# A vision tower's attention: the stack of queries and keys of a pair of images loaded in nine transfers instead of eighteen

**Profiler page.** The page is one execution under the profiler, slowest core; times in us unless marked ns, Lnnn a source line. Parts: engine busy times, 40 slices in busy tenths (PEclk is TensorE's granted clock), DMA queues, the critical chain, the costliest instruction groups (busy, mean ns, idle before and its releaser), DMA issues.

```text
span 6844.0 us, 206963 instructions
## 1 busy us (share of the span) xinstructions
PE 6347.3 (93%) x61394; PEld 5071.4 (74%) x61394; DVE 5544.4 (81%) x18001; ACT 4421.5 (65%) x9012; POOL 2350.4 (34%) x2063
## 2 busy tenths in 40 slices
PE   8899999998999999899999998999999806999989
PEld 8877777776777777677777776777777605888855
DVE  1288888887888887788888887888887797888855
ACT  2277777765777776577777765777776502555555
POOL 0022222263222223522222263222223584444432
PEclk9999999999999999999999999999999957999989
DMA  7644444302444441044444302444441000000002
GB/s 252 225 133 130 129 130 129 92 0 82 130 130 130 129 130 32 11 134 130 130 129 130 101 0 80 130 130 130 129 128 35 14 0 0 0 0 0 0 14 64
DMA packets 561048, 616.86 MB, mean 90 GB/s; under 512 B 85972, under 2 KB 511056, under 8 KB 560912
## 3 DMA queue, kind: packets, MB, share of 16 engines
q1 hardware_dynamic: 560914, 615.28, 30.2%
HBM read 394.28 MB, written 220.60 MB: 90 GB/s over the span
## 4 chain that ended last, share of the span: by engine, by line
PE 87%; DVE 4%; ACT 4%; issue 3%; DMA 0%; POOL 0%; SPq 0%; DVEq 0%; ACTq 0%; POOLq 0%
PE ps L1472 14%; PE ps L1447 13%; PE ps L1487 13%; PE ps L1624 6%; PE ps L1380 4%; PE ps L1513 4%; PE ps L1633 3%; PE ps L1528 3%; PE ps L1419 3%; PE ps L1412 3%; PE ps L1414 3%; ACT U L1253 2%; PE ps L1771 2%; PE ps L1676 2%; PE ps L1689 2%
## 5 line engine op out<-in xcount | busy, mean ns | idle before, releaser
L1178 ACT ACTIVATE U<-ps 99x396 f32<-99x396 f32 x4096 | 1992.7, 500 | 746.8 <-PE ps L1472 696.1
L728 DVE TENSOR_REDUCE mx<-ps 99x2 f32<-99x394 f32 x4096 | 2207.8, 563 | 236.6 <-PE ps L1447 206.3
L509 POOL TENSOR_TENSOR rstd<-ve,half 99x4 f32<-99x4 f32 x704 | 720.8, 1024 | 3514.0 <-DVE ve L699 2759.9
L1447 PE MATMUL ps<-QK 96*99 96x198 f32 x8192 | 1575.1, 284 | 13.5 <-DMA QK<-parts_d 9.6
L1472 PE MATMUL ps<-QK 112*99 112x198 f32 x8192 | 1572.3, 284 | 5.5 <-ACT QK L1168 3.7
L1447 PEld LDWEIGHTS ps<-QK 96*99 96x99 f32 x8192 | 1057.7, 167 | 337.7 <-issue 211.5
L1472 PEld LDWEIGHTS ps<-QK 112*99 112x99 f32 x8192 | 1039.9, 166 | 285.3 <-issue 125.4
L1487 PE MATMUL ps<-U 99*32 99x198 f32 (+1 forms) x16384 | 954.0, 338 | 0.5
L1487 PEld LDWEIGHTS ps<-U 99*32 99x32 f32 (+1 forms) x16384 | 392.0, 109 | 215.5 <-ACT U L1178 2.0
L1633 PE MATMUL ps<-w,U 128*99 128x128 f32 x4096 | 489.4, 273 | 0.0
L1633 PEld LDWEIGHTS ps<-w,U 128*99 128x99 f32 x4096 | 456.8, 166 | 1.2 <-issue 0.7
(11 more groups left out here) (175 smaller groups left out, 11075.9 us busy)
## 6 DMA issues: line engine op xcount, KB each, us to landing
parts_d<-parts SPq DMA_DIRECT2D x256, 792.0 KB, 3.3
QK<-parts_d SPq DMA_DIRECT2D x1536, 99.0 KB, 2.2
QK<-parts_d SPq DMA_DIRECT2D x3072, 49.5 KB, 2.1
U<-in_patches SPq DMA_DIRECT2D x128, 588.0 KB, 4.5
out_h<-H SPq DMA_DIRECT2D x128, 96.0 KB, 1.8
w<-in_fc_w SPq DMA_DIRECT2D x8, 128.0 KB
wqkv<-in_qkv_w SPq DMA_DIRECT2D x4, 192.0 KB
wc<-in_conv_w SPq DMA_DIRECT2D x1, 384.0 KB
```

The source lines that it names most:

```text
L509: nc.gpsimd.tensor_tensor(rstd[:, b, :], ve[:, b, :], half[:, :], ALU.pow).then_inc(s_pw, 1)
L728: nc.vector.reduce_max(mx[:, qt, 2 * t:2 * t + 2], bank(S_BANK + u % 2, TT, W2).rearrange("p (e m) -> p e m", e=2)[:, :, 0:VT], AX.X).then ...
L1178: nc.scalar.activation(PT[:, v, :], bank(T_BANK + v % 2, TT, W2), ACT.Exp, scale=SCALE).then_inc(probs_ready, 1)
L1447: last = nc.tensor.matmul(ps[0:TT, S_BANK + u % 2, e * NT:(e + 1) * NT], QK[0:96, b, t, 0, jj * NT + qt * TT:jj * NT + (qt + 1) * TT], QK[ ...
```

**Starting point.**

- median of 3 runs: 6848.75 us (6844.96 to 6854.31)
- profiled execution, its own time: 6845.76 us
- its span in the profile: 6844.0 us
- TensorE (PE) busy: 6347.3 us, 93%
- VectorE (DVE) busy: 5544.4 us, 81%
- ScalarE (ACT) busy: 4421.5 us, 65%
- chain that ended last: PE: 87%
- DMA queue q1: 560914 packets, 615.28 MB, 30.2% of 16 engines
- mean granted TensorE clock: 0.964

**Reference program.**

```python
for i in range(DEPTH):                                   # 4 layers
    y = layernorm(h, ln1_w[i], ln1_b[i])
    qkv = (y @ qkv_w[i] + qkv_b[i]).reshape(B, NTOK, 3, HEADS, hd)
    qkv = qkv.transpose(2, 0, 3, 1, 4)
    q, k, v = (qkv[0], qkv[1], qkv[2])
    attn = jax.nn.softmax(jnp.einsum('bhnd,bhmd->bhnm', q, k) * scale, axis=-1)
    o = jnp.einsum('bhnm,bhmd->bhnd', attn, v)
    o = o.transpose(0, 2, 1, 3).reshape(B, NTOK, DIM)
    h = h + (o @ proj_w[i] + proj_b[i])
    y = layernorm(h, ln2_w[i], ln2_b[i])
    y = jax.nn.gelu(y @ fc1_w[i] + fc1_b[i], approximate=False)
    h = h + (y @ fc2_w[i] + fc2_b[i])
```

**Change tried.** The nine transfers of a pair now span both images (rows of 396 elements instead of 198), so there are nine a pair instead of eighteen of half the size. They wait for the transposed scores of both images of the pair two before, where the first image's transfers waited for those of the first image alone. One counter a buffer replaces two. `PARTS0` is the starting value of a counter, and moves with the value that it is compared with; nothing else depends on it.

```diff
-    PARTS0 = START - 40
+    PARTS0 = START - 32
@@
-        stack_in = [counter(f"stack_in{i}") for i in range(4)]
+        stack_in = [counter(f"stack_in{i}") for i in range(2)]
@@
                 def store_parts(gp, b):
                     sp.wait_ge(q_low, START + gp + 1)
                     sp.wait_ge(k_low, START + gp + 1)
-                    for jj in range(2):
-                        sp.wait_ge(stack_in[2 * b + jj], START + 72 * (gp - b))
+                    sp.wait_ge(stack_in[b], START + 72 * (gp - b))
                     sp.dma_start(parts_d[b], parts[:, :, :].bitcast(f32)).then_inc(parts_out, 16)
 
-                def load_stack(gp, b, jj):
+                def load_stack(gp, b):
 
 
-                    sp.wait_ge(scoresT_ready, START - 24 + 16 * gp + 8 * jj)
-                    if jj == 0:
-                        sp.wait_ge(parts_out, PARTS0 + 16 + 16 * gp)
-                    own = slice(jj * NT, (jj + 1) * NT)
+                    sp.wait_ge(scoresT_ready, START - 16 + 16 * gp)
+                    sp.wait_ge(parts_out, PARTS0 + 16 + 16 * gp)
                     heads2 = parts_d[b].rearrange("(t r) k n -> r t k n", t=4)
                     heads1 = parts_d[b].rearrange("(t e d) k n -> e d t k n", t=4, e=2)
                     for x, (qpart, kpart) in enumerate(((0, 2), (0, 3), (1, 2))):
                         row = 2 * HD * x
-                        sp.dma_start(QK[row:row + 2 * HD, b, :, 0, own].bitcast(f32),
-                                     heads2[:, :, qpart, own]).then_inc(stack_in[2 * b + jj], 16)
+                        sp.dma_start(QK[row:row + 2 * HD, b, :, 0, :].bitcast(f32),
+                                     heads2[:, :, qpart, :]).then_inc(stack_in[b], 16)
                         for e in range(2):
-                            sp.dma_start(QK[row + HD * e:row + HD * (e + 1), b, :, 1 + e, own].bitcast(f32),
-                                         heads1[e][:, :, kpart, own]).then_inc(stack_in[2 * b + jj], 16)
+                            sp.dma_start(QK[row + HD * e:row + HD * (e + 1), b, :, 1 + e, :].bitcast(f32),
+                                         heads1[e][:, :, kpart, :]).then_inc(stack_in[b], 16)
                 with sp.Fori(0, NPAIR // 2) as r:
                     for b in (0, 1):
                         gp = L * NPAIR + 2 * r + b
                         store_parts(gp, b)
-                        for jj in (0, 1):
-                            load_stack(gp, b, jj)
+                        load_stack(gp, b)
@@
                     if u == 0:
-                        pe.wait_ge(stack_in[2 * b + jj], stack_landed(gp, b))
+                        pe.wait_ge(stack_in[b], stack_landed(gp, b))
```

**Forecast.** The prediction took TensorE's gapless matmuls to bound the attention: zero change in the steady stretch, and up to 4 us lost at four layer starts with about as much given back. It expected 6849 us, between 6838 and 6868 us.

**After the run.** The kernel now needs 7.9% more time.

The changed kernel took 7372.39 us, median of 4 runs (7367.83 to 7426.98), against 6847.84 us before. The ratio is 1.0785, 95% interval 1.0741 to 1.0828: 525 us slower. The profiled execution took 7367.83 us, with a span of 7366.0 us and a mean granted clock of 0.941 (0.964 before).

What follows compares the result with a forecast made beforehand.

Steps and rivals of the forecast that it cites:

- TensorE bounds the attention, and transfers matter only if a stack lands late: Attention of four layers: matmuls without gaps, 15.7 us a pair; TensorE idled only 9.6 us, four times, for these transfers.
- Starting the first image's transfers at the later point leaves room: Steady stretch: all nine transfers wait for the later point; slack before the scores shrinks from some 8.5 to some 2 us.
- The issues keep their pace, 0.43 us each: SyncE's queue: nine issues took 2038.05 to 2042.12 us; at that pace the stack is there at about 2044.0 us.
- A whole stack of 1188 KB moves at the store's 240 GB/s and lands within 7.2 us of the release: Stack loads: 5.0 us for the bytes plus 2.2 us landing, there at 2045.2 us, 0.8 us before the scores.
- The starts of the four layers cost up to 4 us, and as much is given back: Layer starts: first stack up to 1 us later each; second pair's store some 4 us earlier gives about as much back.
- The strongest way to slower: bound by bytes at the old pace (594 KB in 4.07 us), 2.3 us late, 7420 us: Stack loads: 8.1 us, landing at 2048.4 us, late in each of some 250 pairs; any slower outcome had chance 0.15.
- The chance of 0.15 for slower: Whole kernel: chance of slower, beside 0.77 for within 0.2% and 0.08 for faster by over 0.2%.

**Why the prediction was wrong.**

The forecast was 6849 us, between 6838 and 6868 us, that is no change; measured were 7372.39 us.

The main cause: the nine full transfers must all land in the 8.2 us between the release of the stack (the end of the last transposed scores that read the buffer's old contents) and the first scores, and as they are shaped, three into 32 partitions and six into 16 partitions, one group of 32 after another, they took 9.4 us. That is a stop of TensorE of some 1.3 us in each of 252 pairs (346 us of waits). The granted clock then fell from a mean of 0.964 to 0.941, and the same matmuls took 189 us more. With the six transfers of 16 partitions spread over 32 partitions each, their count, bytes, length of rows and order of issue unchanged, though not the order in which they read their rows, the kernel took 6858.42 us instead of 7372.39 us (6847.84 us before).

Point by point:

- *TensorE bounds the attention, and transfers matter only if a stack lands late.* Right, and the profile before shows it: 600.00 us busy in 600 us.
- *Starting the first image's transfers at the later point leaves room.* Right for transfers of the size of before. With that alone in the kernel before, it took 6846.37 us, ratio 1.0002; its first nine have all landed 5.7 us after the first of them is issued (the last is issued 3.65 us after the first and lands 2.1 us later).
- *The issues keep their pace, 0.43 us each.* Right: nine took 4.1 us in the changed kernel too.
- *A whole stack of 1188 KB moves at the store's 240 GB/s and lands within 7.2 us of the release.* This is the step that failed. The store reads all 128 partitions in one transfer; the loads write 32 or 16. Measured, the stack took 9.4 us, 2.2 us more than the sum allowed, and the slack was 0.8 us by that sum. Before, this limit was hidden: each burst was 594 KB, issued over 4.1 us, with its DMA engines busy for 0.38 to 0.40 of the stretch (2031.7 to 2037.9 and 2038.1 to 2044.1 us), so the landing of 2.2 us said nothing of how transfers of twice the size would queue up. Taken to be 2.2 us still, it came out at 4.4 to 4.7 us, and 5.7 us for the last.
- *The starts of the four layers cost up to 4 us, and as much is given back.* Too small, though it weighs little: the longest waits for a stack, one at each start of a layer, add up to 20.4 us in the changed kernel (5.3, 4.8, 5.1 and 5.2 us), 10.8 us more than the 9.6 us before.
- *The strongest way to slower: bound by bytes at the old pace (594 KB in 4.07 us), 2.3 us late, 7420 us.* The measured time is near it by luck, as the mechanism was not the one given. The rate of before was set by the issues and not by the bytes: when the same 1188 KB with the same rows of 1584 bytes was written to 64 partitions a transfer, the kernel took 6941 us (partitions 0 to 63) and 6875 us (32 to 95). And the lateness was 1.3 us a pair, not 2.3; the rest of the loss came from the clock, a term that the prediction did not have. The chance of 0.15 for slower was too small for a slack of 0.8 us out of 8 that rested on the rate of another transfer.

What shows that it is where a transfer writes: in the table, the stack is the median time from the first issue to the last landing, and the waits are those of TensorE before the scores, both between 1900 and 2500 us. In the kernels with nine transfers a pair, TensorE at its upper clock is ready for the stack 8.0 to 8.2 us after the first issue, and the waits follow from that.

| kernel | stack, us | waits, us (times) | time, us |
|---|---|---|---|
| before, half transfers of one image | 5.7 | none | 6848 |
| changed | 9.4 | 45.4 (34) | 7372 |
| changed, neighbours write different groups | 8.7 | 22.2 (36) | 7055 |
| all nine into partitions 0 to 63 | 8.2 | 4.3 (20) | 6941 |
| all nine into partitions 32 to 95 | 7.8 | none | 6875 |
| changed, the six smaller into 32 partitions | 7.8 | none | 6858 |
| changed, other rows read | 9.7 | 51.1 (30) | 7943 |

Partitions 32 to 95 in place of 0 to 63, with nothing else changed, took the landings from 3.1 to 3.4 us down to 2.5 to 2.8 us. The order of the changed kernel's own transfers, with nothing else changed, took 0.7 us off the stack. Another pattern of reads with unchanged destinations left the landings at 4.2 to 4.3 us; that kernel was slower still, because each issue took 0.6 instead of 0.43 us and the mean granted clock was 0.877.

The Trainium skill, SBUF — State Buffer, section Door 1: The DMA port swizzle, states that a transfer's bandwidth depends on how many of 16 ports its partitions reach: 0 to 15 reach four, 0 to 31 eight, 0 to 63 the same eight, 64 to 127 the other eight. The order of the landings fits that: 4.4 to 4.7 us with 16 partitions in six of the nine, 3.7 us with 32, 3.1 to 3.4 us with 0 to 63, and 2.5 to 2.8 us with 32 to 95, which has both halves. By that section 32 partitions and 0 to 63 reach equally many ports; the landings of these two also differ in the pace of the issues, 0.43 and 0.6 us, so they can't be compared closely. The kernels' times follow the stack of the table, which holds that pace too, and not the landings. By its asymptotes of 109 and 218 GB/s an estimate is 8.4 us for the nine transfers one after another, and 5.6 us with the six spread over 32 partitions; the traces have 9.4 and 7.8 us from the first issue to the last landing, so the estimated gain of 2.8 us came out at 1.6 us. The same page of the Trainium skill, section "Can I just issue two DMAs to hit both halves?", says that two transfers in flight on different halves gain only 6% over a single one, because they serialize. The trace is not far from that: the other order, in which the last three transfers still share a group, shortened the stack by 0.7 us of 9.4, some 7%. It gave 318 us of 525 us back only because the stack was 1.2 us over its deadline: the idle time before the scores fell by 166 us, and the clock gave back 146 us.

What stays open: how much of the loss is the 16 partitions by themselves and how much the neighbours that share a group. In the run that spread the six transfers over 32 partitions the reads had another order as well, and a kernel with 32 partitions and the very same reads was not tried.

**What to carry to other kernels.**

A load that lands in 2 us because its issues are spread out says nothing of its rate: before doubling the bytes of each, ask how many partitions each one writes, and take the rate from a transfer that writes as few, not from one that spans all 128. When transfers must be merged ahead of a deadline, spread each over more partitions (32 instead of 16 was enough here), look at which ones they are too (32 to 95 did better than 0 to 63), and let neighbours go to different ones; and put the bytes that are needed first into transfers of their own, as the halves for each image did here. A short stop in every period of an engine that had none can cost more than the stops: 336 us of added idle time before the scores came with 189 us of clock here. It need not be in proportion: with the other order of issues, 171 us of added idle time came with 43 us.

**What the runs showed of the hardware.**

- Fewer and longer rows did not mean less DMA time. With 42% fewer packets the DMA engines' time grew from 2067 to 2696 us (30.2% of 6844.0, 36.6% of 7366.0); with as many packets written to partitions 32 to 95, and read in another order, it was 1914 us (27.9% of 6861.6).
- An issue took 0.43 us or 0.6 us for the same bytes and number of rows. It was 0.6 us when each partition took neighbouring rows of the stored parts, and when 64 partitions were written; nine issues then took 5.7 to 5.8 us instead of 4.1 us. No run isolates why.
- The granted clock over 1900 to 2500 us was 1.00 for a TensorE without gaps, 0.95 with stops of some 1.3 us each 17 us, and 0.85 with waits up to 2.2 us each 20 us. With the other order of issues, which left shorter stops (22.2 us in that stretch, up to 1.1 us), it was 1.00.
- The store of 792 KB, untouched by the change, landed in 5.1 us instead of 3.3 us. It was issued at 2020.88 us, while loads were still under way (the last landed at 2024.31 us); in the kernel before, the last load had landed some 0.3 us ahead of the store issued at 2044.05 us. No run isolates this.
